# The expert terms of the last three tiles of a decoder layer, summed by TensorE with the identity

## What was changed

For tiles 0 to 12 the expert step stays as it is. For tiles 13, 14 and 15 (`LATE = 13`), TensorE sums in one PSUM bank, with the identity as one operand: `y2` (`late_base`), the four terms that ScalarE scaled (`late_low`, which now waits term by term) and the terms of experts 4 to 7 (`late_rest`). Experts 4 to 7 are scaled on ScalarE for tiles 13 and 14, in four instructions each. For tile 15 VectorE scales them in one instruction of 512 columns and adds them in pairs in one of 256 (`late_halves`), so that TensorE sums two. The layer norm reads the sum from PSUM. `moe_add`, `moe_mix` and `moe_sum` are gone for these tiles. The banks of the last tiles' steps in `HOME` are others, and the calls of about the last fifth stand in another order on TensorE, ScalarE, VectorE and GpSimd.

```diff
+LATE = 13
...
+            def late_base(k):
+                b, i = k % 2, k - LATE
+                after(pe, "xat_y2", k + 1)
+                bank_free(pe, "late_total", i)
+                nc.tensor.matmul(view("late_total", i)[:, 0, :], ident[:], y2[:, b, :], start=True, stop=False).then_inc(S["late_begun"], 1)
+
+            def late_low(k):
+                b, i = k % 2, k - LATE
+                for e in range(4):
+                    after(pe, "late_term", 4 * i + e + 1)
+                    nc.tensor.matmul(view("late_total", i)[:, 0, :], ident[:], terms[:, b, e, :], start=False, stop=False)
+
+            def late_rest(k):
+                b, i = k % 2, k - LATE
+                total = view("late_total", i)[:, 0, :]
+                count = 4 if k < TILES - 1 else 2
+                if k == TILES - 1:
+                    after(pe, "late_halves", 1)
+                for e in range(count):
+                    if k < TILES - 1:
+                        after(pe, "late_high_term", 4 * i + e + 1)
+                    last = nc.tensor.matmul(total, ident[:], high_terms[:, b, e, :], start=False, stop=(e == count - 1))
+                last.then_inc(S["late_sum"], 1)
...  TensorE's calls, end
             xat_turn_probs(15)
             moe_turn(14)
+            moe_experts(13, 1)
+            moe_logits(14)
             xat_values(15)
-            moe_logits(14)
+            late_base(13)
             moe_experts(14, 0)
-            moe_experts(13, 1)
+            late_low(13)
             moe_experts(14, 1)
+            late_base(14)
+            late_rest(13)
+            late_low(14)
             moe_turn(15)
+            late_rest(14)
             moe_logits(15)
+            moe_experts(15, 0)
             moe_experts(15, 1)
-            moe_experts(15, 0)
+            late_base(15)
+            late_low(15)
+            late_rest(15)
...  ScalarE
+            def late_scale(k):
+                b, i = k % 2, k - LATE
+                after(act, "moe_m0_ps", k + 1)
+                after(act, "moe_c", k + 1)
+                added(act, k - 2)
+                for e in range(4):
+                    nc.scalar.activation(terms[:, b, e, :], view("late_experts_0", i)[:, e, :], ACT.Copy,
+                                         scale=moe_c[:, b, e:e + 1]).then_inc(S["late_term"], 1)
+
+            def late_high(k):
+                b, i = k % 2, k - LATE
+                after(act, "moe_m1_ps", k + 1)
+                after(act, "moe_c", k + 1)
+                after(act, "late_sum", i - 1)
+                for e in range(4):
+                    nc.scalar.activation(high_terms[:, b, e, :], view("late_experts_1", i)[:, e, :], ACT.Copy,
+                                         scale=moe_c[:, b, 4 + e:5 + e]).then_inc(S["late_high_term"], 1)
...  ScalarE's calls, end
             moe_copy(14)
             moe_copy_logits(14)
-            moe_scale(13)
+            late_scale(13)
             moe_exp(14)
-            moe_scale(14)
+            late_high(13)
+            late_scale(14)
+            late_high(14)
             moe_copy(15)
             moe_copy_logits(15)
             moe_exp(15)
-            moe_scale(15)
+            late_scale(15)
...  VectorE
+            def late_high(k):
+                b, i = k % 2, k - LATE
+                after(dve, "moe_m1_ps", k + 1)
+                after(dve, "moe_c", k + 1)
+                after(dve, "late_sum", i - 1)
+                nc.vector.tensor_tensor(high_terms[:, b, :, :], view("late_experts_1", i),
+                                        moe_c[:, b, 4:8].unsqueeze(2).to_broadcast([P, 4, P]), ALU.mult).then_inc(S["late_high"], 1)
+
+            def late_halves(k):
+                b, i = k % 2, k - LATE
+                after(dve, "late_high", 1)
+                nc.vector.tensor_tensor(high_terms[:, b, 0:2, :], high_terms[:, b, 0:2, :], high_terms[:, b, 2:4, :], ALU.add).then_inc(S["late_halves"], 1)
...  VectorE's calls, end
             xat_out(15)
             moe_weights(14)
             xat_stats(15)
-            moe_layernorm(11)
             xat_moments(15)
-            moe_mix(13)
-            moe_stats(12)
-            xat_layernorm(15)
-            moe_sum(13)
             moe_moments(12)
             moe_stats(13)
-            moe_mix(14)
+            xat_layernorm(15)
+            moe_stats(14)
             moe_top(15)
-            moe_layernorm(12)
             moe_choose(15)
             moe_moments(13)
+            moe_layernorm(12)
             moe_weights(15)
-            moe_sum(14)
-            moe_stats(14)
             moe_moments(14)
             moe_layernorm(13)
+            late_high(15)
             moe_layernorm(14)
-            moe_mix(15)
-            moe_sum(15)
+            late_halves(15)
             moe_stats(15)
             moe_moments(15)
             moe_layernorm(15)
```

More of the change, by code:

```diff
@@ L51 @@
     "max_turn": "0733676753272014",
[L52 to L68, removed]
+    "probs": "1253375302654215141224305043056252132667606715514420064630475351",
+    "att_values": "7115176432677641",
+    "att_back": "2165553615073154",
+    "att_turn": "7556512500323151",
+    "att_project": "2150451511303774",
+    "ffn_turn": "2311103401270534",
+    "ffn_gate": "3135771537616514",
+    "ffn_up": "2751004754337747",
+    "ffn_down": "0456041034422317",
+    "xat_turn": "4766266562722311",
+    "xat_scores": "2701531432012111",
+    "xat_turn_probs": "6211666161343010",
+    "xat_values": "6764657031273070",
+    "moe_turn": "7031353722731771",
+    "moe_logits": "1046370767400771",
+    "moe_experts_0": "4765762352047",
+    "moe_experts_1": "6230412652040",
+    "late_experts_0": "177",
+    "late_experts_1": "411",
+    "late_total": "304",
 }
@@ L108 @@
     "moe_experts_0": "moe_terms",
-    "moe_experts_1": "moe_high"}
+    "moe_experts_1": "moe_high",
+    "late_experts_0": "late_term",
+    "late_experts_1": "late_high_term",
+    "late_total": "moe_out"}
+READS = {"late_experts_0": (4, 0), "late_experts_1": (4, 0), "late_total": (1, LATE)}
 ALU = mybir.AluOpType
@@ L126 @@
 moe_xT_ps moe_xT moe_logits_ps moe_top moe_negm moe_e moe_pick moe_rd moe_c moe_lg
-moe_m0_ps moe_m1_ps moe_terms moe_pairs moe_first moe_acc moe_high moe_z moe_stats moe_mv moe_rs moe_out
+late_high late_halves late_begun late_sum late_term late_high_term moe_m0_ps moe_m1_ps moe_terms moe_pairs moe_first moe_acc moe_high moe_z moe_stats moe_mv moe_rs moe_out
 """.split()
@@ L248, in decoder_layer @@
         acc = sb("acc", [P, 2, 2, P])
+        high_terms = sb("high_terms", [P, 2, 4, P])
         scratch = nc.dram_tensor("qk_scratch", [2, 3 * PARTS - 1, P, P], BF16).ap()
@@ L267, in bank_free, with mixed, summed_ready, weighed @@
                 after(eng, *held[bank])
-            held[bank] = READER[fill], k + 1
+            each, first = READS.get(fill, (1, 0))
+            held[bank] = READER[fill], each * (k + 1) + first
+        def mixed(eng, k):
+            if k < LATE:
+                after(eng, "moe_high", k + 1)
+            else:
+                after(eng, "late_begun", k + 1 - LATE)
+        def summed_ready(eng, k):
+            if k < LATE:
+                after(eng, "moe_z", k + 1)
+            else:
+                after(eng, "late_sum", k + 1 - LATE)
+        def weighed(eng, k):
+            if k < LATE:
+                after(eng, "moe_terms", k + 1)
+                after(eng, "moe_high", k + 1)
+            else:
+                after(eng, "late_term", 4 * (k + 1 - LATE))
+                after(eng, "late_high_term", 4 * (k + 1 - LATE))
+        def added(eng, k):
+            if k < LATE:
+                after(eng, "moe_first", k + 1)
+            else:
+                after(eng, "late_sum", k + 1 - LATE)
         block = stack.enter_context(nc.Block())
@@ L725, in _ @@
             keep_causal(14, 0)
-            ffn_residual(12)
+            keep_causal(14, 1)
             moe_ln_power(7)
-            keep_causal(14, 1)
             xat_ln_power(10)
             keep_causal(15, 0)
+            ffn_residual(12)
             moe_ln_power(8)
@@ L734, in _ @@
             ffn_ln_power(11)
+            xat_residual(11)
             ffn_ln_power(12)
             ffn_residual(13)
-            xat_residual(11)
             ffn_power(14)
             ffn_residual(14)
+            xat_residual(12)
             moe_ln_power(9)
-            xat_residual(12)
             ffn_power(15)
@@ L744, in _ @@
             moe_add(10)
+            xat_ln_power(12)
+            ffn_ln_power(13)
             ffn_residual(15)
-            ffn_ln_power(13)
-            xat_ln_power(12)
+            ffn_ln_power(14)
             xat_residual(13)
-            ffn_ln_power(14)
             xat_residual(14)
@@ L752, in _ @@
             moe_add(11)
+            moe_add(12)
             xat_ln_power(13)
-            moe_add(12)
+            xat_ln_power(14)
             moe_ln_power(10)
             xat_residual(15)
-            xat_ln_power(14)
```

(102 more changed lines are left out.)

## The computation

```python
probs = softmax(x @ Wr)                      # 8 experts
topk_p, topk_i = top_k(probs, 2)
# each chosen expert: (x @ Wi[e]) @ Wo[e], weighted with its topk_p; the two are summed
x = layernorm(x + sum_of_weighted_experts)
```

## Baseline

| | before |
|---|---|
| time, median of 3 | 226.09 us |
| profiled execution | 226.2 us, span 224.2 us |
| PE busy | 207.9 us (93%) |
| DVE busy | 184.0 us (82%) |
| ACT busy | 172.2 us (77%) |
| POOL busy | 140.7 us (63%) |
| last 7 us (217 to 224): PE, DVE, ACT, POOL busy | 0.00, 3.70, 0.99, 2.27 us |

### Profiler output for the unedited kernel

One profiled execution on the slowest core, in us unless ns is written; L12 is line 12 of the kernel. 1 busy time (PEld: TensorE's weight loads), 2 busy tenths in 40 slices (PEclk: granted clock), 3 DMA queues, 4 the chain that ended last, 5 costly groups with the idle time before them and its releaser, 6 DMA issues.

```text
span 224.2 us, 6948 instructions
## 1 busy us (share of the span) xinstructions
PE 207.9 (93%) x2170; PEld 173.5 (77%) x2170; DVE 184.0 (82%) x667; ACT 172.2 (77%) x663; POOL 140.7 (63%) x302
## 2 busy tenths in 40 slices
PE   7889999999999999999999999999998999998840
PEld 3569988998988799799778988798795898874310
DVE  3673775479879799987998999989997897999984
ACT  4799987986898796889699889986677867646730
POOL 5454545637568765777468766974648847548452
PEclk9999999999999999999999999999999999999997
DMA  4998645575732424002300464434560000000001
GB/s 101 258 263 196 175 112 127 142 163 115 178 110 52 105 55 108 0 7 49 108 1 16 107 165 107 121 99 107 139 151 7 6 24 15 16 0 1 12 24 35
DMA packets 33715, 20.05 MB, mean 89 GB/s; under 512 B 20496, under 2 KB 31248, under 8 KB 33680
## 3 DMA queue, kind: packets, MB, share of 16 engines
q1 hardware_dynamic: 32992, 19.35, 34.6%
q10 hardware_dynamic: 688, 0.26, 0.4%
HBM read 14.16 MB, written 5.24 MB: 87 GB/s over the span
## 4 chain that ended last, share of the span: by engine, by line
PE 57%; DVE 16%; ACT 9%; issue 7%; DMA 5%; SPq 4%; POOL 2%; POOLq 0%; DVEq 0%; ACTq 0%
PE ps L966 8%; PE ps L931 5%; PE ps L843 5%; PE ps L1048 5%; PE ps L898 4%; PE ps L920 4%; PE ps L989 4%; DMA k_stack<-qk_scratch 3%; PE ps L877 3%; PE ps L857 3%; PE ps L900 2%; DVE acc L2488 2%; PE ps L780 2%; PE ps L1029 2%; SPq L343 2%
## 5 line engine op out<-in xcount | busy, mean ns | idle before, releaser
L2373 DVE TENSOR_REDUCE neg_max<-ps 128x4 f32<-128x512 f32 x64 | 43.1, 677 | 4.9 <-PE ps L900 4.6
L1707 ACT ACTIVATE probs<-ps 128x512 f32<-128x512 f32 x64 | 38.5, 607 | 4.2 <-PE ps L920 3.9
L464 POOL TENSOR_TENSOR lrs<-mv,neghalf 128x1 f32<-128x1 f32 x48 | 26.6, 555 | 23.9 <-DVE mv L2418 8.4
L464 POOL TENSOR_TENSOR rs<-ss,neghalf 128x1 f32<-128x1 f32 x48 | 27.2, 569 | 21.3 <-ACT junk L1626 21.0
L966 PE MATMUL ps<-xT,guT 128*128 128x128 f32 x256 | 34.0, 276 | 0.0
L1048 PE MATMUL ps<-w_moe,y2T 128*128 128x512 f32 x64 | 32.6, 599 | 0.4 <-ACT terms L1786 0.4
L966 PEld LDWEIGHTS ps<-xT,guT 128*128 128x128 f32 x256 | 31.2, 192 | 0.3
L524 POOL TENSOR_SCALAR_AFFINE_SELECT probs<-probs 128x600 f32<-128x600 f32 x32 | 24.3, 760 | 7.5 <-ACT probs L1707 7.2
L898 PE MATMUL ps<-k_stack,q_stack 125*128 125x128 bf16 x256 | 24.9, 219 | 1.2 <-DMA k_stack<-qk_scratch 1.0
L920 PE MATMUL ps<-q_stack,k_stack 128*128 128x128 bf16 x256 | 24.8, 219 | 0.0
L920 PEld LDWEIGHTS ps<-q_stack,k_stack 128*128 128x128 bf16 x256 | 18.9, 99 | 3.8 <-issue 2.3
(11 more groups left out here) (156 smaller groups left out, 585.5 us busy)
## 6 DMA issues: line engine op xcount, KB each, us to landing
q_stack<-qk_scratch SPq DMA_DIRECT2D x48, 96.0 KB
k_stack<-qk_scratch SPq DMA_DIRECT2D x48, 96.0 KB
qk_scratch<-qk_parts SPq DMA_DIRECT2D x16, 192.0 KB, 2.7
ctx_sb<-in_ctx_dram SPq DMA_DIRECT2D x4, 256.0 KB, 3.7
qk_scratch<-qk_parts SPq DMA_DIRECT2D x16, 64.0 KB, 2.6
out_dram<-x_all SPq DMA_DIRECT2D x16, 64.0 KB, 1.6
x_all<-in_x_dram SPq DMA_DIRECT2D x2, 256.0 KB, 3.1
raw<-in_L_ffn_Wi_dram SPq DMA_DIRECT2D x1, 512.0 KB, 5.4
```

Source lines behind the costliest of these rows:

```text
L464: nc.gpsimd.tensor_tensor(dst, src, neghalf[:], ALU.pow).then_inc(S[rsd], 1)
L1707: nc.scalar.activation(probs[:, b, n, :, :], view("probs", 4 * k + n), ACT.Exp, scale=HD ** -0.5).then_inc(S["att_p"], 1)
L2373: nc.vector.tensor_reduce(neg_max[:, b, QUARTER * n:QUARTER * n + QUARTER], view("scores", 4 * k + n), AX_X, ALU.max, negate=True).then_in ...
```

## Forecast, written ahead of the run

The prediction took tile 15's serial chain, no engine's total, as the bound. It summed -1.3 us behind the expert weights and +0.2 us ahead of them to -1.1 us, forecasting 225.0 us, range 223.8 to 226.5.

## Measured

Change in run time: +0.93%.

The kernel became slower: 228.20 us median of 4 runs (227.72 to 229.26) against 226.22 us (225.13 to 226.82), ratio 1.0093, 95% interval 1.0055 to 1.0131. (The ratio given with a run is not exactly the quotient of the two medians, here 1.0088.) The profiled execution took 227.72 us with a span of 226.0 us. TensorE is busy 214.3 us (95%), VectorE 181.4 us (80%), ScalarE 173.7 us (77%) and GpSimd 137.0 us (61%): the work moved as meant, 2.6 us off VectorE and 3.7 us off GpSimd.

What follows compares the result with a forecast made beforehand.

Steps and rivals of the forecast that it cites:

- the tail: From tile 15's expert weights to the last statistics: summing in PSUM on TensorE starts the statistics 1.3 us earlier.
- VectorE gets free in front of tile 15's cross-attention norm: Ahead of tile 15's weights: VectorE loses tiles 13 and 14's mixing and sums, so up to 0.5 us comes free.
- the reordered calls: Calls before 205 us in their new order: effect unknown to about 1 us either way.
- the stretch ahead of tile 15's weights: Before tile 15's expert weights: two effects nearly cancel, net 0.2 us lost.
- the new sums in TensorE's line: Tile 15's copy, and logits behind tile 14's sums on TensorE, come about 0.3 to 0.7 us later than they could.
- strongest way to a slower kernel: In-order TensorE: 2.3 us of ScalarE's new terms all delay tile 15, giving 227.1 us; slower by over 0.5% had 0.12.

## Looking back

### Why the prediction was wrong

It forecast 225.0 us (223.8 to 226.5), mostly faster; the kernel took 228.20 us, 0.93% slower.

**Right: the tail.** The prediction said that from tile 15's expert weights to the last statistics the sum in PSUM saves 1.3 us. It saved 1.42 us: 2.52 us from the end of the weights to the statistics, against 3.94 us.

**Right only in the old order: VectorE gets free in front of tile 15's cross-attention norm.** The prediction said that without the mixing and sums of tiles 13 and 14 "up to 0.5 us" comes free there. With the new sums and the old order the norm came 0.55 us earlier against the last attention maximum. In the full change next to nothing of it was left: from tile 15's cross-attention sum to its norm it is 2.51 us against 2.55 us. The new order puts tile 13's statistics, which wait 0.64 us for TensorE's sum, ahead of this norm on VectorE, and tile 12's power ahead of tile 15's on GpSimd (two powers in 1.06 us).

**Wrong, and the main cause: the reordered calls.** The prediction put the stretch ahead of tile 15's weights at 0.2 us lost, and left the new order of calls as unknown to about 1 us either way. The order costs over 2 us, and it is why the kernel became slower. Counted from the end of the last attention maximum, tile 13's norm ends at 30.30 us before and 32.49 us after, before any of the new sums runs. A kernel with the new order and banks but the old sums has it at 32.48 us; one with the new order, the new sums and the old banks at 32.65 us and takes 228.29 us; one with the old order and banks and the new sums has it at 30.29 us and takes 226.41 us, the time of the kernel before (ratio 0.9998, 0.9963 to 1.0033). The last two differ in the order of calls alone, and the last norm of the layer comes 2.47 us later in the new order. So the order of calls makes the 2 us, not the banks and not the sums. It shows as small waits in a stretch where TensorE was full and VectorE nearly so: in 190 to 195 us VectorE was busy 4.85 us before and 3.94 us after, TensorE 5.00 and 4.55 us. Two that the trace names are TensorE's 0.45 us for ScalarE's copy, as a gate matmul of 1.06 us no longer stands between turn and use, and VectorE's 0.67 us for GpSimd's power, as a norm stands right behind its own moments.

No single call was found to be the cause. With four calls put back, among them those behind VectorE's two waits of 0.67 us, tile 15's cross-attention sum came 1.35 us earlier, but the last norm only 0.39 us: VectorE then waited 2.07 us for TensorE's sum of tile 13, ahead of tile 15's norm. With the new sums and the new order on one engine alone, tile 13's norm was late by 0.71 us (TensorE), 2.32 us (VectorE) and 0.51 us (ScalarE). VectorE's alone makes the last norm as late as the order of all four engines with the same banks (49.18 us after the maximum, and 49.26 us), but one of its waits, of 1.1 us for TensorE, is only 0.2 us in the full change. Which of VectorE's moves matter stays open, and GpSimd's order alone was not run.

**Mis-sized, and covered by the late norm: the new sums in TensorE's line.** The prediction said that tile 15's copy and logits come 0.3 to 0.7 us late behind the new terms and sums. In the full change they do: from the end of tile 15's norm to its logits it is 1.32 us against 0.74 us before, 0.58 us more (about 0.2 us of it is a wait for the turn's new bank, which ScalarE was still reading), and 0.36 us more up to the weights. But that is luck, since the norm came so late that most of the sums had run before it. With the new sums in the old order it is 2.1 us: tile 15's norm is 0.55 us early and its weights 1.56 us late. TensorE takes its matmuls in the order of the program. The norm was done at 212.38 us, its turn ran at 214.25 us behind 16 matmul records of sums of tiles 13 and 14, and the logits waited for 8 more. The prediction had taken ScalarE's terms as the limit and had not added up TensorE's own 1.06 us for each four sums. This takes back the tail's gain, which is why the new sums in the old order win nothing; so the forecast of 225.0 us would have been too low without the new order as well. With tile 15's steps put ahead of tile 14's sums its weights came 1.95 us earlier than with those sums first, and the kernel took 225.30 us beside 225.82 us of the kernel before (ratio 0.9983, 0.9962 to 1.0005).

The Trainium skill says the same of the engine, in "TensorE: Matmul & The Clock Gate", Part 3 (packing small matmuls), "The mechanism": matmuls start and end strictly in program order, and only weight loads are pulled ahead of them. The trace agrees: for the 1.87 us from 212.38 to 214.25 us the turn stood behind the sums, with its input ready.

**The sum of the change**, from the last maximum: 3.40 us lost by tile 15's cross-attention sum, 0.04 us won in its norm, 0.36 us lost up to the weights, 1.36 us won behind them: 2.36 us lost. The medians differ by 1.98 us. The prediction's strongest way to a slower kernel, 227.1 us by the sums in tile 15's way, named a real cost, but the order was the larger one: by the ends of the layer's last norm, the new sums in the old order lose 0.25 us in all and the new order 2.47 us more, of which the new banks give 0.36 us back.

### What to carry to other kernels

When a change comes with a new order of calls, price the order by itself, and if you can, measure it by itself, as here with the same sums and banks (226.41 us in the old order beside 226.35 us for the kernel before, 228.29 us in the new order beside 225.82 us): in the stretch where engines are full, look at each pair of producer and consumer that was moved together (turn and use of its copy, moments and the norm that needs a power between them), since each gap there is lost time. Work given to an in-order engine costs the critical tile whatever stands ahead of it, even when the engine was idle there before: here 1.87 us for one turn. Put the last tile's steps ahead of the sums of tiles that have slack. The same holds on VectorE, where statistics that wait for a sum stood ahead of the last tile's norm. And removing a wait that the profile names is worth little when the next one stands right behind it: test the order as a whole.

### What the runs showed of the hardware

The part up to the last maximum, the same calls in all eleven kernels, ended anywhere from 174.49 to 176.74 us in the profiled executions, a scatter as large as the effect (the time of the kernel before itself went from 225.21 to 227.58 us in one session). What stood behind it repeated: `y2` of tile 13 at 30.30, 30.29 and 30.28 us in three kernels with the same order, and at 32.49 and 32.48 us in two others. A common zero late in the program made differences of 0.3 us readable in single profiles.

TensorE's granted clock fell while it waited. With the new order, the new banks and the old sums, TensorE did nothing from 213.81 to 220.22 us; the granted clock was 1.00 until 217 us and 0.50 from 218 to 224 us, and the four expert records took 3.44 us in place of 1.96 us.

Sums with the identity are cheap back to back: 8 records of 128x128 fp32 in 1.06 us, 0.13 us each, though a single one, such as a turn, shows about 0.3 us. The last norm's application took 0.41 us reading PSUM in the kernel after, where it took 0.35 us from SBUF before:

```profile
223.61 0.41 DVE L2435 TENSOR_SCALAR x_all<-ps,mv,lrs 128x128 f32<-128x128 f32 x1 [0.67 <-POOL lrs L504]
```

The Trainium skill, "Perfetto Trace Analysis", "Optimizing Scalar/DVE Operations", gives VectorE about 60 ns of access overhead on SBUF and 125 ns on PSUM as busy time, and says that the profiled latency is about twice this; so PSUM would cost 65 ns more by the first, and by our estimate some 130 ns by the second. The 0.06 us here agree with the first; the statistics, 0.30 us from PSUM against 0.29 us from SBUF, show almost none of it.
